# The causal mask of the row maxima: added by VectorE in the maximum's own instruction, in place of two matmuls a head

## What was changed

The two mask matmuls of each of the 64 causal heads go, with their two constants. GpSimd makes a 128x512 f32 tile `causal`, zero but for -1e30 above the diagonal in its last 128 columns. In the causal layer VectorE's reduction becomes a `tensor_tensor_reduce` that adds the fitting columns of that tile to the bank, scales by -1, writes the result to a scratch tile in SBUF (`seen`) and takes the minimum into `nmax`. The other layers keep their reduction. The static list is not touched.

```diff
@@ -406,8 +406,8 @@
-        ident_h = sb("ident_h", [128, 3, 128], bf16)
-        mask_h = sb("mask_h", [128, 3, 128], bf16)
+        causal = sb("causal", [128, N])
+        seen = [sb(f"seen{i}", [128, N]) for i in range(MAX_BANKS)]
...
@@ -619,20 +620,20 @@
             def constants():
-                pool.memset(ident16[:, :], 0.0)
-                pool.memset(ident_h[:, :, :], 0.0)
-                pool.memset(mask_h[:, :, :], 0.0).then_inc(pool_step, 1)
+                pool.memset(ident16[:, :], 0.0).then_inc(pool_step, 1)
...
-                pool.affine_select(out=ident_h[:, :, :], in_=ident_h[:, :, :], compare_op=ALU.not_equal, fill=1.0,
-                                   base=-HALF, pattern=[[HALF, 3], [-1, 128]], channel_multiplier=1)
-                pool.affine_select(out=mask_h[:, :, :], in_=mask_h[:, :, :], compare_op=ALU.is_ge, fill=NEG,
-                                   base=-HALF, pattern=[[HALF, 3], [-1, 128]], channel_multiplier=1).then_inc(consts_ready, 1)
...
+            def causal_mask():
+
+                pool.memset(causal[:, :], 0.0).then_inc(pool_step, 1)
+                pool.wait_ge(pool_step, 4)
+                pool.affine_select(out=causal[:, N - 128:N], in_=causal[:, N - 128:N], compare_op=ALU.is_ge, fill=NEG,
+                                   base=0, pattern=[[-1, 128]], channel_multiplier=1).then_inc(causal_ready, 1)
...
@@ -668,6 +669,8 @@
+                elif s == ("v", 0, 0):
+                    causal_mask()
...
@@ -941,8 +944,14 @@
-                    nc.vector.tensor_reduce(nmax[:, n % NMAX_SLOTS, c:c + 1], smax[i % MAX_BANKS][:, 0:max_keys(j)],
-                                            AX.X, ALU.max, negate=True).then_inc(smax_free, 1)
+                    found, w = nmax[:, n % NMAX_SLOTS, c:c + 1], max_keys(j)
+                    if CAUSAL[JOBS[j][0]]:
+
+                        dve.wait_ge(causal_ready, 1)
+                        nc.vector.tensor_tensor_reduce(seen[i % MAX_BANKS][:, 0:w], smax[i % MAX_BANKS][:, 0:w], causal[:, N - w:N], -1.0, -NEG,
+                                                       ALU.add, ALU.min, found).then_inc(smax_free, 1)
+                    else:
+                        nc.vector.tensor_reduce(found, smax[i % MAX_BANKS][:, 0:w], AX.X, ALU.max, negate=True).then_inc(smax_free, 1)
@@ -1146,14 +1155,8 @@
-                    last = mm(smax[i % MAX_BANKS][:, 0:n], qx[l % 2][rows_, h % PLACES, q_slice(j)], kx[l % 2][rows_, k_place(l, h), 0:n],
-                              start=True, stop=not CAUSAL[l])
-                    if CAUSAL[l]:
-                        for i2 in range(2):
-                            plane = 1 - h // PLACES + i2
-                            last = mm(smax[i % MAX_BANKS][:, n - 128:n], ident_h[rows_, plane, :], mask_h[rows_, plane, :],
-                                      start=False, stop=i2 == 1)
-                    last.then_inc(smax_full, 1)
+                    mm(smax[i % MAX_BANKS][:, 0:n], qx[l % 2][rows_, h % PLACES, q_slice(j)], kx[l % 2][rows_, k_place(l, h), 0:n],
+                       start=True, stop=True).then_inc(smax_full, 1)
```

More of the change, by code:

```diff
@@ L467, in program @@
         masked_done = sem("masked_done")
+        causal_ready = sem("causal_ready")
         o_cleared = sem("o_cleared")
@@ L621, in constants @@
             def constants():
-                pool.memset(ident16[:, :], 0.0)
-                pool.memset(ident_h[:, :, :], 0.0)
-                pool.memset(mask_h[:, :, :], 0.0).then_inc(pool_step, 1)
+                pool.memset(ident16[:, :], 0.0).then_inc(pool_step, 1)
                 pool.wait_ge(pool_step, 3)
                 pool.affine_select(out=ident16[:, :], in_=ident16[:, :], compare_op=ALU.not_equal, fill=1.0,
-                                   base=0, pattern=[[-1, 128]], channel_multiplier=1)
-                pool.affine_select(out=ident_h[:, :, :], in_=ident_h[:, :, :], compare_op=ALU.not_equal, fill=1.0,
-                                   base=-HALF, pattern=[[HALF, 3], [-1, 128]], channel_multiplier=1)
-                pool.affine_select(out=mask_h[:, :, :], in_=mask_h[:, :, :], compare_op=ALU.is_ge, fill=NEG,
-                                   base=-HALF, pattern=[[HALF, 3], [-1, 128]], channel_multiplier=1).then_inc(consts_ready, 1)
+                                   base=0, pattern=[[-1, 128]], channel_multiplier=1).then_inc(consts_ready, 1)
                 for i in range(2):
                     pool.memset(vx[i][:, :, HD:HD + 1], 1.0).then_inc(consts_ready, 1)
+            def causal_mask():
[3 more added lines that the diff above has]
+                                   base=0, pattern=[[-1, 128]], channel_multiplier=1).then_inc(causal_ready, 1)
             def gated(l):
```

## The computation

```python
# layer 1 of 0..3, for each of 16 heads, t = 512 tokens, hd = 8
scores = jnp.einsum('bhqd,bhkd->bhqk', q, k) * scale
causal = jnp.tril(jnp.ones((t, t), bool))
scores = jnp.where(causal, scores, -jnp.inf)
attn = jax.nn.softmax(scores, axis=-1)
out = jnp.einsum('bhqk,bhkd->bhqd', attn, v)
```

## Where the time went without the edit

| | before |
|---|---|
| time, median of 3 (lowest, highest) | 233.24 us (232.79, 233.49) |
| span of the profiled execution, slowest core | 230.7 us |
| TensorE matmul busy (PE) | 199.1 us, 86% |
| VectorE busy (DVE) | 145.0 us, 63% |
| ScalarE busy (ACT) | 142.1 us, 62% |
| GpSimd busy (POOL) | 47.6 us, 21% |
| chain that ended last, by engine | PE 62%, DVE 14%, ACT 10%, issue 5%, DMA 4% |

### One profiled run, no edit

How to read it: one execution, slowest core, us unless ns; L and a number is a source line. 1 busy time by engine, 2 the same in 40 slices (tenths; PEclk the granted TensorE clock), 3 DMA queues, 4 the chain that set the end, 5 groups by cost and what they waited for, 6 DMA issues and landing times.

```text
span 230.7 us, 6181 instructions; the slowest of 8 cores (228.9 to 230.7 us)
## 1 busy us (share of the span) xinstructions
PE 199.1 (86%) x2419; PEld 134.2 (58%) x2419; DVE 145.0 (63%) x394; ACT 142.1 (62%) x290; POOL 47.6 (21%) x97
## 2 busy tenths in 40 slices
PE   0689998999998997996998898999978889997773
PEld 0589544656665664774776665667537664434552
DVE  4788769989979764556578846790625549601231
ACT  7373765987777577563344666679874552777241
POOL 6563000454401020001041120240422100000121
PEclk9999999999999999998589999999999999979999
DMA  3999231000000000000000000000000000000000
GB/s 79 182 364 287 82 80 18 4 5 1 6 1 4 0 6 3 0 3 0 4 0 4 0 4 6 0 4 4 3 0 0 0 3 0 4 0 3 0 1 11
DMA packets 7246, 6.77 MB, mean 29 GB/s; under 512 B 1757, under 2 KB 6194, under 8 KB 7218
## 3 DMA queue, kind: packets, MB, share of 16 engines
q1 hardware_dynamic: 7218, 6.38, 10.1%
HBM read 5.67 MB, written 0.07 MB: 25 GB/s over the span
## 4 chain that ended last, share of the span: by engine, by line
PE 62%; DVE 14%; ACT 10%; issue 5%; DMA 4%; SPq 2%; POOL 2%; DVEq 0%; ACTq 0%
PE o_acc L1214 12%; PE smax L1149 7%; DVE nmax L944 7%; PE st L1194 7%; PE spare L1334 6%; DMA wada<-in_wada 4%; PE spare L1345 3%; PE spare L1381 3%; PE st L1254 3%; ACT probs L721 3%; PE spare L1131 3%; PE smax L1232 2%; PE spare L1261 2%; PE st L1189 2%; PE smax L1154 2%
## 5 line engine op out<-in xcount | busy, mean ns | idle before, releaser
L944 DVE TENSOR_REDUCE nmax<-smax 128x1 f32<-128x512 f32 (+3 forms) x144 | 77.6, 593 | 14.7 <-PE smax L1154 9.4
L721 ACT ACTIVATE probs<-st 128x512 f32<-128x512 f32 x120 | 65.4, 594 | 14.3 <-PE st L1194 10.3
L1149 PE MATMUL smax<-kx,qx 64*128 64x512 bf16 (+3 forms) x144 | 37.8, 355 | 3.5 <-DVE nmax L944 2.5
L1214 PE MATMUL o_acc<-probs,vx 128*9 128x128 f32 x960 | 39.3, 279 | 0.5 <-POOL probs L697 0.4
L1194 PE MATMUL st<-qx,kx 64*128 64x128 bf16 x416 | 32.9, 221 | 1.4 <-ACT probs L721 0.7
L668 POOL TENSOR_TENSOR rstd<-ve,minus_half 128x1 f32<-128x1 f32 (+1 forms) x17 | 10.5, 617 | 91.7 <-DVE ve L912 76.8
L1214 PEld LDWEIGHTS o_acc<-probs,vx 128*9 128x9 f32 x960 | 19.7, 90 | 11.0 <-issue 2.9
L1194 PEld LDWEIGHTS st<-qx,kx 64*128 64x128 bf16 x416 | 21.2, 96 | 8.4 <-ACT probs L721 5.2
L1149 PEld LDWEIGHTS smax<-kx,qx 64*128 64x128 bf16 x144 | 11.3, 94 | 20.2 <-DVE nmax L944 8.7
L1254 PE MATMUL st<-lay_k,ident 128*128 128x256 bf16 x129 | 19.4, 273 | 0.3 <-ACT probs L721 0.3
L775 ACT ACTIVATE kx<-spare,edge 128x512 bf16<-128x512 f32 (+1 forms) x19 | 12.5, 664 | 11.1 <-PE spare L1334 11.0
(11 more groups left out here) (142 smaller groups left out, 293.7 us busy)
## 6 DMA issues: line engine op xcount, KB each, us to landing
wada<-in_wada SPq DMA_DIRECT2D x3, 384.0 KB, 10.1
row<-in_row_vecs SPq DMA_DIRECT2D x1, 896.0 KB, 8.7
wqkv<-in_wqkv SPq DMA_DIRECT2D x3, 192.0 KB, 9.1
qx<-parts SPq DMA_DIRECT2D x12, 48.0 KB
wup<-in_wup SPq DMA_DIRECT2D x2, 256.0 KB, 6.7
wdown<-in_wdown SPq DMA_DIRECT2D x2, 256.0 KB, 7.5
wup<-in_wup SPq DMA_DIRECT2D x1, 341.0 KB
x<-in_x SPq DMA_DIRECT2D x2, 128.0 KB, 2.3
```

The lines of the kernel that those rows point to most:

```text
L721: nc.scalar.activation(probs[:, v % PROB_SLOTS, :], st[v % ST_BANKS][:, :], ACT.Exp, scale=SCALE).then_inc(exp_done, 1)
L944: nc.vector.tensor_reduce(nmax[:, n % NMAX_SLOTS, c:c + 1], smax[i % MAX_BANKS][:, 0:max_keys(j)], AX.X, ALU.max, negate=True).then_inc(sm ...
L1149: last = mm(smax[i % MAX_BANKS][:, 0:n], qx[l % 2][rows_, h % PLACES, q_slice(j)], kx[l % 2][rows_, k_place(l, h), 0:n], start=True, stop= ...
L1214: last = mm(o_acc[VW * r:VW * r + HD + 1, 128 * g:128 * g + 128], vx[l % 2][:, H * kt + R * g + r, :], probs[:, v % PROB_SLOTS, 128 * r:12 ...
```

## Expected

TensorE was taken to bound the kernel where the causal layer runs, roughly 95 to 160 us. 233.2 - 4.6 (mask matmuls) + 2.5 (VectorE) = 231.1, taken as 231.4 us for chain overlap; range 228.3 to 234.8.

## Timing with the edit

The edit saved 0.77% of the run time.

The changed kernel takes 231.62 us (median of 8 runs) where the kernel before takes 233.5 us in the same calls: ratio 0.9923, 95% interval 0.9899 to 0.9947, so 1.8 us or 0.8% faster. The prediction said 231.4 us.

What follows compares the result with a forecast made beforehand.

Steps and rivals of the forecast that it cites:

- The sum and the side: Whole kernel: 233.2 - 4.6 + 2.5 = 231.1, taken as 231.4 us; chance 0.58 of faster by over 0.3%.
- the two terms of the sum: Causal layer: 4.6 us gained by removing TensorE's mask matmuls, 2.5 us lost to VectorE's added work.
- The gain of TensorE: Causal layer: removing 128 mask matmuls gains their 2% of the chain that ended last, about 4.6 us of 230.7.
- what the next chain holds: Whole run: part of what leaves one chain is held by the next, so 231.4 us instead of 231.1.
- The cost on VectorE: Causal row maxima: second instruction about 154 ns, perhaps 80 hidden; 5 to 6 us VectorE time, 2.5 us lost.
- the listed 13.9 us: TensorE, causal layer: busy time of the 128 removed matmuls; they overlap their neighbours, so less comes free.
- The named way to a slower kernel: Causal layer: idler TensorE keeps the clock low some 5 us longer or it falls again; 235 us; slower: 0.28.
- GpSimd's constants: Before the first max in both kernels and off the chain; no time counted for them.

## Review

### Why the prediction was right, and where two of its terms were not

**The sum and the side.** The prediction was 231.4 us, about 2 us under the kernel before; measured were 231.62 us, 1.8 us less (ratio 0.9923, interval 0.9899 to 0.9947). The main cause of the gain is the removal of the 128 mask matmuls from TensorE: with these left out and VectorE's plain reduction kept, the kernel took 231.33 us against 233.08, ratio 0.9933, the same within noise. On a core that entered the causal stretch (from the last row maxima of the first layer to those of the causal layer) at 81.2 us in both executions, the stretch took 74.3 us before and 72.3 us after, and the rest of the run 74.0 and 74.1 us. The number was met by luck: the two terms of the sum were each about 2 us too large.

**The gain of TensorE was set too high.** The prediction took the mask matmuls' share of the chain, 2% or 4.6 us, as what would come off, less 0.3 us for what the next chain holds. The size fits TensorE's own work: its busy time in the stretch fell by 4.3 us at an unchanged mean clock. But only about 2.4 us came off the stretch when the mask matmuls alone were left out (74.3 to 71.9 us); TensorE's idle time rose by 2.0 us, and by 2.3 us with the change. Among the waits of TensorE, those for VectorE's maxima went from 1.7 to 3.1 us:

```profile
PE smax L1149 <- DVE nmax L944: 1.7, 4, 0.6
```

```profile
PE smax L1158 <- DVE nmax L951: 3.1, 6, 1.1
```

(us in total, times, longest; first the kernel before, then after.) They are not the new instruction's doing, for without any mask and with the old reduction they were 3.0 us. So 1.3 of the 2.0 us are waits for VectorE's maxima. With the reductions of the causal layer cut to 64 columns, leaving out the mask matmuls shortened the stretch by 2.8 us, so VectorE's pace holds back only part; the idle time still rose by 1.2 us, of which the waits for the maxima were 0.3 (0.9 to 1.2 us). The rest was not traced to one wait.

**The cost on VectorE was set far too high, and this is the step that was most wrong.** The prediction expected a second small instruction of about 154 ns, 80 ns of it hidden, so 5 to 6 us of VectorE time and 2.5 us lost in the run. The second instruction is there, at 83 ns. But it overlaps the body before it and the one behind it: maxima over 384 columns follow one another every 0.475 us after and every 0.467 us before. VectorE's busy time in the stretch rose by 0.6 us. With the mask matmuls kept and the new instruction put in, the kernel took 232.55 us against 233.08, ratio 0.9991 (0.9969 to 1.0014); the stretch was 0.2 us longer. Without mask matmuls, the new instruction in place of the old reduction made the stretch 0.4 us longer (71.9 to 72.3 us), and the average core's span 0.7 us (227.8 to 228.5 us). The two errors, some 2 us each, cancelled: 4.6 less 2.5 was forecast, about 2.4 less 0.4 happened in the stretch.

**Most of the listed 13.9 us was never TensorE's alone.** The prediction said that less than that would come free, since they overlap their neighbours; it did not say which neighbours. The matmuls of a head use 64 of the 128 rows, and the list alternates heads of the two halves. In the trace a 512-column matmul of one half and a 128-column matmul of the other start 10 ns apart, and mask matmuls start between those of the other half; a block of two heads took 0.66 us with four mask matmuls and 0.54 us without. One mask matmul over all 128 rows, half as many in number, took this away: the same block took 1.51 us and the kernel 247.93 us, part of it through a lower clock (a mean of 0.83 in the stretch, against 0.93). And with the mask matmuls doubled the kernel took 236.38 us: the second pair costs 3.7 us (ratio 1.016), the first 1.6 us (ratio 0.9933). In its trace some mask matmuls stand with nothing beside them, 57 ns from start to start. The Trainium skill's page "TensorE: Matmul & The Clock Gate", Part 3, "Packing small matmuls — row/col tiling", says that matmuls in distinct row groups run at the same time; the trace agrees, with starts 10 ns apart. The Trainium skill's page "TensorEngine Tiling (Array Packing)", "Key Properties", says that changing the tiling mode drains TensorE; the trace agrees in that a 128-row matmul started 0.32 us after the 64-row matmul ahead of it, where in the kernel before a 64-row mask matmul started 0.23 us after the same.

**The clock took back a part.** The named way to a slower kernel was a clock that stays low some 5 us longer, or falls again, because TensorE is idler. It did not stay low longer: on the core that entered at 81.2 us, TensorE was idler in the stretch (8.7 us and not 6.4), but the mean granted clock was 0.93 in both, and the 10 us from 110 us on ran at 0.63 before and 0.65 after. But it did fall again. In the profiled execution of the changed kernel it fell once more on three of eight cores: at about 131 us, at 184 us and at 201 us. Before, it did so on one core, at 202 us. Where it fell at 184 us, which was on the slowest core, the rest of the run behind the stretch took 75.5 us and not 74.0; where it fell at 201 or 202 us, 74.9 or 75.0. Inside the stretch six of eight cores had the lower mean clock (0.93 and not 0.95) after, and three before, which costs 0.7 to 0.8 us. The average core gained 1.3 us, cores with equal clocks 2.0. Falls at 131 and 184 us (the second anywhere from 180 to 190 us) were seen on 9 of the 24 cores profiled without mask matmuls, and on none of the 32 profiled with two or four 64-row mask matmuls a head; that the idler TensorE is their cause was not shown. The gain was not taken back as a whole. GpSimd's constants, as forecast, moved nothing: the core above reached the causal stretch at 81.2 us in both kernels.

### What to carry to other kernels

The busy time of a group of small matmuls says little about what their removal gives: look in the timeline for what starts beside them, and take the fall of TensorE's busy time as the ceiling, of which here about half became waiting. Compare cores with the same granted clock before a difference of 1 or 2 us is put down to the change. What a second VectorE instruction costs is read from the step between back-to-back pairs, not from its own duration. Before matmuls of 64 rows are merged into fewer of 128 rows, see whether the halves run side by side; here the merged form made the kernel 6.5% slower, though part of that came through the clock.

### What the runs showed of the hardware beyond that

- The accumulator's read takes 83 ns and starts 70 to 80 ns before the body's recorded end, together with the next body; the step grew by about 10 ns.
- Passing between matmuls of 64 and of 128 rows at the full clock: 0.32 us from a 512-column matmul to the 128-row mask behind it, and 0.16 to 0.17 us from that mask to the next matmul of 64 rows, in place of some 0.23 us and 0.05 us between starts where all use 64 rows.
- With 128-row mask matmuls the granted clock was 0.50 and 0.52 of full speed in the windows from 110 to 130 us, where TensorE showed 10.00 us busy of 10 in both; in the kernel before, the same windows had 0.63 and 1.00. Why the clock stayed down is open.
- The clock fell again late in the run on single cores, for some 3 us (estimated from the two windows that follow): on core 6 of the changed kernel it was 0.62 from 184 to 187 us and 0.81 from 187 to 190 us, after TensorE had been busy 4.6 of the 6 us from 178 us on. The rest of the run became 1.5 us longer.
